# Order of the first GpSimd and VectorE instructions, an extra activation on epsilon and four extra products of constants, in a decoder layer

**Trace summary.** One profiled execution on the slowest core, in us unless ns is written; L12 is line 12 of the kernel. 1 busy time (PEld: TensorE's weight loads), 2 busy tenths in 40 slices (PEclk: granted clock), 3 DMA queues, 4 the chain that ended last, 5 costly groups with the idle time before them and its releaser, 6 DMA issues.

```text
span 513.7 us, 10097 instructions
## 1 busy us (share of the span) xinstructions
PE 442.7 (86%) x2588; PEld 386.1 (75%) x2589; DVE 354.4 (69%) x979; ACT 276.6 (54%) x558; POOL 260.0 (51%) x328
## 2 busy tenths in 40 slices
PE   0799999999999989998578739899999999999273
PEld 0678898989898888887576628788888888888152
DVE  2177489999999989999987640455555555555365
ACT  0566795987978888898456111334343434333000
POOL 4310060722868857485876672355656565666300
PEclk9999999999999999999868958999999999999789
DMA  8978200000210202111024865654444444440298
GB/s 297 357 235 327 124 17 6 1 20 2 66 43 1 105 5 75 36 53 56 6 83 158 332 206 203 177 174 141 142 150 150 129 153 145 150 129 2 90 402 328
DMA packets 36135, 67.74 MB, mean 132 GB/s; under 512 B 6515, under 2 KB 27136, under 8 KB 35456
## 3 DMA queue, kind: packets, MB, share of 16 engines
q1 hardware_dynamic: 28464, 49.93, 29.3%
q0 software_dynamic: 7632, 17.33, 9.3%
HBM read 43.37 MB, written 27.92 MB: 139 GB/s over the span
## 4 chain that ended last, share of the span: by engine, by line
PE 46%; DVE 27%; issue 7%; ACT 7%; DMA 5%; POOL 3%; SPq 3%; DVEq 0%; POOLq 0%; ACTq 0%
PE pB L1053 15%; PE pC L1066 8%; DVE prod L1579 4%; PE pA L1045 3%; DVE prod L1591 3%; DMA WGU<-z_scratch 3%; PE pY L646 3%; PE pA L638 3%; DVE prod L1582 3%; PE pY L1061 2%; PE pC L678 2%; PE pY L647 2%; DVE st L1567 1%; ACT WGU L1144 1%; PE pA L630 1%
## 5 line engine op out<-in xcount | busy, mean ns | idle before, releaser
L599 POOL DMA_INDIRECT z_scratch<-YB,scol x95 | 93.4, 984 | 76.3 <-issue 52.8
L1053 PE MATMUL pB<-WGU,YB 128*128 x380 | 97.8, 380 | 0.1
L1053 PEld LDWEIGHTS pB<-WGU,YB 128*128 128x128 f32 x380 | 71.7, 190 | 10.5 <-issue 0.7
L1526 ACT ACTIVATE YB<-pB 128x128 f32<-128x128 f32 x95 | 26.4, 277 | 90.5 <-PE pB L1053 90.4
L2194 DVE COPY YB<-pY 128x128 f32<-128x128 f32 x95 | 27.6, 291 | 59.1 <-PE pY L1061 58.9
L646 PE MATMUL pY<-YB,TOEP 128*128 128x144 f32 x256 | 60.8, 321 | 5.4 <-POOL YB L466 3.5
L473 POOL TENSOR_SCALAR rs<-mv 128x2 f32<-128x2 f32 x24 | 6.2, 260 | 103.5 <-DVE mv L1571 103.0
L466 POOL TENSOR_TENSOR YB<-ctx_f 128x512 f32<-128x512 f32 (+3 forms) x64 | 52.7, 858 | 10.9 <-DMA ctx_f<-in_ctx_t 6.1
L1066 PE MATMUL pC<-WDN,YB 128*128 x190 | 57.3, 384 | 0.0
L646 PEld LDWEIGHTS pY<-YB,TOEP 128*128 128x128 f32 x256 | 42.0, 201 | 9.3 <-POOL YB L466 3.8
L1136 ACT ACTIVATE YB<-pY 128x288 f32<-128x288 f32 x64 | 40.4, 674 | 12.2 <-DVE prod L1582 7.3
(11 more groups left out here) (193 smaller groups left out, 1017.2 us busy)
## 6 DMA issues: line engine op xcount, KB each, us to landing
WGU<-z_scratch SPq DMA_DIRECT2D x16, 512.0 KB, 10.7
YB<-xs_scratch SPq DMA_DIRECT2D x48, 136.0 KB, 2.1
prod<-xs_scratch SPq DMA_DIRECT2D x48, 136.0 KB, 2.2
WGU<-in_w_gu SPq DMA_DIRECT2D x1, 4870.0 KB, 17.6
xs_scratch<-zeros SPq DMA_DIRECT2D x1, 4352.0 KB, 23.0
WDN<-in_w_dn SPq DMA_DIRECT2D x1, 4096.0 KB, 14.1
X<-in_x SPq DMA_DIRECT2D x8, 256.0 KB, 2.7
ctx_f<-in_ctx_t SPq DMA_DIRECT2D x8, 256.0 KB, 2.6
```

What stands on the lines that cost most here:

```text
L599: pool.indirect_dma_start(out=z_dram, out_offset=bass.IndirectOffsetOnAxis(scol[:, u:u + 1], 0), in_=res[u % NR], in_offset=None, bounds_c ...
L1053: last = nc.tensor.matmul(pB[:, (u % 2) * 512:(u % 2) * 512 + 2 * INNER], xgT[u % 2][:, k * P:(k + 1) * P], WGU_E[:, bass.ds(e * NC + k, 1 ...
```

**Old kernel.**

| | us |
|---|---|
| median of 3 runs | 516.62 |
| the profiled execution's own time | 515.59 |
| its span in the trace | 513.7 |
| TensorE busy (matmul) | 442.7 (86%) |
| VectorE busy | 354.4 (69%) |
| ScalarE busy | 276.6 (54%) |
| GpSimd busy | 260.0 (51%) |

**Task.**

```python
def _layernorm(x, axis=-1, eps=1e-05):
    m = jnp.mean(x, axis=axis, keepdims=True)
    v = jnp.var(x, axis=axis, keepdims=True)
    return (x - m) / jnp.sqrt(v + eps)

x = x + _L0_attn_ref(_layernorm(x, axis=-1), ...)        # conv of 4 taps, q, k, v, gates, a scan, group norms, Wo
x = x + _L0_xattn_ref(ctx_2048, ctx_2048, _layernorm(x, axis=-1), ...)
        # kv = k_i * v_j for all pairs (i, j) of a head of 8, a causal convolution of each along the
        # features, then a product with q; k and v are both the context
x = x + _L0_ffn_ref(_layernorm(x, axis=-1), ...)         # 32 experts, the best 4 of each token
```

**Change tried.** GpSimd's list begins with the factors of group 0, and the first three steps of the context's products follow. VectorE raises only the semaphores of the statistics and writes epsilon ahead of the statistics of group 0; it raises the others, and does its other three memsets, behind them. ScalarE runs one activation (Identity, the function of the norm) on epsilon, into a tile that nothing reads. TensorE runs four matmuls on constants into PSUM that nothing reads, and waits for the constants ahead of the wait for the normed rows.

```diff
+        unread = sb("unread", [P, 1])
@@ gpsimd
+            input_factors(0)
             context_pairs_a(0)
-            input_factors(0)
             context_pairs_b(0)
             input_factors(1)
@@ tensor
             def input_T(g):
+                if first(g):
+                    pe.wait_ge(const_in[0], 16 * 2)
+                    keep_clock(4)
                 ig_ready.done(pe, g - 1)
                 xn_ready.done(pe, g)
-                if first(g):
-                    pe.wait_ge(const_in[0], 16 * 2)
                 transposed(xn, pV, xn_tr)
@@ scalar
             act.wait_ge(eps_set, 1)
+            nc.scalar.activation(unread[:, 0:1], eps[:, 0:1], ACT.Identity, scale=eps[:, 0:1], bias=eps[:, 0:1])
             act.sem_inc(silu_ready, AHEAD)
@@ vector
-            for s in (*stats, *aggr, ssmax, ssk, ...):
+            for s in (*stats, *aggr):
                 dve.sem_inc(s.sem, s.per)
-            for s in (hid_ready, hidT_ready, res_ready):
-                dve.sem_inc(s, AHEAD)
             nc.vector.memset(eps[:], LN_EPS).then_inc(eps_set, 1)
-            nc.vector.memset(zeros[:], 0.0).then_inc(zeros_set, 1)
-            ...
+            def raise_rest():
+                for s in (ssmax, ssk, ...):
+                    dve.sem_inc(s.sem, s.per)
+                for s in (hid_ready, hidT_ready, res_ready):
+                    dve.sem_inc(s, AHEAD)
+                nc.vector.memset(zeros[:], 0.0).then_inc(zeros_set, 1)
+                nc.vector.memset(cum[:], 0.0).then_inc(plan, 1)
+                nc.vector.memset(TRI[:, 1, :], 1.0).then_inc(plan, 1)
@@
             input_stats(0)
+            raise_rest()
             input_stats(1)
```

More of the change, by code:

```diff
@@ L1546, in _ @@
         def _(dve):
[L1547 to L1550, removed]
+            for s in (*stats, *aggr):
                 dve.sem_inc(s.sem, s.per)
-            for s in (hid_ready, hidT_ready, res_ready):
-                dve.sem_inc(s, AHEAD)
             nc.vector.memset(eps[:], LN_EPS).then_inc(eps_set, 1)
-            nc.vector.memset(zeros[:], 0.0).then_inc(zeros_set, 1)
-            nc.vector.memset(cum[:], 0.0).then_inc(plan, 1)
-            nc.vector.memset(TRI[:, 1, :], 1.0).then_inc(plan, 1)
+            def raise_rest():
+                for s in (ssmax, ssk, rk_ready, qeps, ssq, kv_step, kv_ready, bt_ready, mem_ready, memvar,
+                          r2_ready, o_step, ovar, ovar_eps, r3_ready, gated, x1_ready, prods_of0, prods_of2,
+                          prods_of3, prods_of5, redd, x2_ready, rt, per_expert, weight_step, cum_ready, place_step,
+                          less_ready):
+                    dve.sem_inc(s.sem, s.per)
[4 more added lines that the diff above has]
+                nc.vector.memset(TRI[:, 1, :], 1.0).then_inc(plan, 1)
             def x2_of(g, b=None):
```

**After the run.** Faster: a run takes 1.5% less time than it did.

| | before | after |
|---|---|---|
| median, us | 516.39 (4 runs, 515.63 to 516.88) | 508.01 (4 runs, 507.24 to 510.52) |
| the profiled execution's own time, us | 515.59 | 508.68 |
| its span, us | 513.7 | 506.8 |

The ratio is 0.9847, with a 95% interval of 0.9809 to 0.9886: faster by 1.5%, or 5.9 to 9.9 us of 516.39. The prediction was 509.1 us.

What follows compares the result with a forecast made beforehand. The prediction took the chain through group 0's norm to bound the start, and TensorE, busy 39.18 of 40 us in fixed order, to pass the gain on: 7.1 + 0.8 - 0.4 = 7.5 us, 509.1 us, range 507.0 to 512.0.

Steps and rivals of the forecast that it cites:

- The factors end at 6.7 us in place of 12.54.: GpSimd, group 0: statistics end at about 4.9 us, factors keep their 1.74 us and end 5.9 us earlier.
- The table load leaves the chain, 1.3 us.: ScalarE, ahead of the first norm: the table load is over before the factors end, 1.3 us more saved.
- The first transpose comes at about 8 us.: TensorE's first transpose, behind the norm of group 0: at about 8 us against 15.07, some 7.1 us earlier.
- the four matmuls on constants fill TensorE's idle time: TensorE, ahead of the first transpose: four matmuls on constants occupy time otherwise idle; no duration given.
- Work ahead of the first projection saves 0.8 of up to 1.9 us.: TensorE's first projection, 3.78 us against 1.89 later: warming saves up to 1.9 us, counted as 0.8.
- The lead is handed on, less 0.4 us.: Rest of the kernel: TensorE's fixed order moves everything with the earlier start; 0.4 us taken off for small collisions.
- VectorE's postponed semaphores might delay the next group.: Group 1 statistics: about 3.5 us postponed, then load waits and lower clock give all back, 517.7 us; slower had chance 0.02.

**Why the prediction was right, and which of its steps was not.**

The main cause of the gain is the order on GpSimd. Before, the factors of the first norm stood behind three products of the context, which waited for a load until 8.01 us. With this swap alone the kernel took 512.05 us (ratio 0.9896, that is 3.7 to 7.1 us less than before), and with this swap undone in the full change 515.76 us (ratio 0.9981). The full change has ratios of 0.9847 and 0.9849 in two measurements, 508.01 and 509.04 us. Below, its first and its second trace are the profiled executions of these two measurements.

- *The factors end at 6.7 us in place of 12.54.* Right: 6.89. The statistics ended at 4.86, where 4.9 was forecast. That VectorE's shorter start brought these 0.93 us (6 additions to semaphores and one memset ahead of the statistics) is read from the two traces; it wasn't tried by itself. By the diff there were 38 additions before, and not 42 as the prediction has it; its sum doesn't use the count.
- *The table load leaves the chain, 1.3 us.* It did leave it: it ran from 2.32 to 3.60 us. But the full 1.3 us did not reach the transposes, since the products of constants had taken its place. With the activation on epsilon left out, the table load came back behind the factors, and the transposes started at 9.69 us, against 9.37 and 8.84 in the two traces of the full change: 0.32 and 0.85 us. That kernel took 511.41 us in its single execution, but its projection was slow besides, so this time isn't the price of the table load.
- *The first transpose comes at about 8 us.* This step failed: 9.37 us, and 8.84 in the second trace. I took it that "the four matmuls on constants fill TensorE's idle time" and gave them no duration. They start when the constants land, at 5.79 us, take 3.78, and so hold TensorE past the normed rows, ready at 8.09. With the products left out the transposes started at 8.30. The width of these matmuls was in the diff, and a row of before had the price of such a matmul: the slow projection's eight took 3.78 us, 472 ns apiece.
- *Work ahead of the first projection saves 0.8 of up to 1.9 us.* This step has no support: it is not a fixed gain. The same kernel's projection took 1.99 us in the first trace and 3.78 in the second. The reason given, that TensorE idles again before the transpose, was wrong too: the products ran until the transposes. The net effect of the products on the start of the Toeplitz matmuls was 0.74 us earlier in the first trace and 0.65 later in the second, each against the kernel without them (31.54 us). With them left out the ratio was 0.9867 (0.985 to 0.9883); no gain of theirs is shown. So two errors of the sum, the transposes that came 1.4 us later and the projection that was 1.0 us quicker than counted, partly cancelled in the first trace. That the sum came so close is luck to this extent. In the second trace both terms fell short of the forecast, and the lead was 6.4 to 6.6 us; its execution, of 510.70 us, was the slowest of the four of its measurement, so one trace doesn't fix the lead to a tenth.
- *The lead is handed on, less 0.4 us.* It is handed on; the 0.4 is no fixed cost. In the first trace the lead was 7.79 us at the first Toeplitz matmuls, 7.83 at 254 us of the kernel after, and 7.29 at the first expert matmul; in the second it was 6.40 and then 6.57, and without the products 7.05 and then 7.31. The half microsecond of the first trace went at the end of the pipeline, where the clock rose later in the work (0.63 against 0.70 over 8 us of the same work).
- *VectorE's postponed semaphores might delay the next group.* They didn't matter. The second group's statistics began at 9.25 us in place of 12.68, and its factors were made behind the context's products, at 14.20 us in place of 15.47.

The sum of 7.5 us and the measured 7.9 (5.9 to 9.9) agree, with two of its terms off in opposite directions. What the swap does not bring, some 2.5 us by the two ratios (0.9896 and 0.9847), comes from the other three parts together. With the products of constants left out and the rest kept, the transposes stood 2.36 us ahead of those with the swap alone (8.30 against 10.66), which is mainly the earlier statistics (0.93) and the table load (1.28); the two were not measured one by one.

**What to carry to other kernels.**

In a pipeline whose lists are fixed and whose first stage nothing overlaps, look at the head as a race of loads. The work that needs only the first load goes first on every engine, and work that waits for a later load stands behind it: that one swap gave 5.4 us (3.7 to 7.1) of 7.9. A fill-in matmul meant to raise TensorE's clock has a price of its own at the slow level, 3.78 us here for four, and it moves the chain onto the load of its operands; compare its end with the moment when the real work is ready. Take a second trace of the same kernel before you put a level of the clock down to an edit.

**What the runs showed of the hardware.**

**The moment when TensorE speeds up varies from run to run.** In the first 20 us the rows record a granted clock of 1.00, in before and in both traces of after, yet four transposes took 1.11 us at 15.07 us of before, just what they took at 261.90 us where 0.50 is recorded, and 0.60 us at 23.38 us of after. So the durations, and not the recorded clock, tell the level at the start. The full change began its products at 5.79 us in one trace and had the higher level by 11.2; in the other it began at 5.26, never idled for more than 0.75 us in the rows, and still ran slow at 14. With six products, from 4.76 us on, the level rose before they were over, at 9.86 us. The Trainium skill, TensorE: Matmul & The Clock Gate, Part 1, says that the activity monitor runs freely and isn't reset when a kernel starts, so that the same kernel sees its transition at different points. The two traces agree with that. The section puts the spread of this point at about 500 ns either way; here the level was up 5.4 us behind the first product in one trace and still down 8.7 us behind it in the other, and the measurement decides. No run here shows the monitor itself.

**GpSimd's small operations were slower while VectorE multiplied.** Negating the means took 0.22 us in both the kernel before and after, where VectorE was idle at that moment. With the GpSimd order alone changed, it took 0.46, at 6.33 us, in the middle of VectorE's eight multiplications for the taps (5.71 to 7.35), and the power took 0.87 us in place of 0.72. Without the activation on epsilon the multiplications ran from 4.70 to 6.38 us, and the two took 0.46 and 0.88. The amount varies: in three other traces with this overlap (the second of the full change, the one without the products, the one with six) the negation took only 0.26 to 0.30 us, and the power 0.75 to 0.88. These are coincidences in time, not isolated by an experiment. The Trainium skill, SBUF — State Buffer, section "Who interferes with whom", names a port pair that GpSimd shares with VectorE and that only one of them holds at a time, and counts `tensor_scalar` among the operations of VectorE that can take it. The longer rows agree with that; no run here shows the ports.

**The table load for one activation took 1.28 us wherever it stood**, at 2.32 us beside the first loads as well as at 12.63 in the chain.
